# Two attention leads in another order: half projections between maxima, placing sets in one piece

## The chip, the core and the metric

The kernel runs on one core of a Trainium2 chip. The metric is the device time of one execution in microseconds, and lower is better. Before the change it takes 2095.14 us (median of 3 runs, 2093.66 to 2095.36). Engines are named as in the profile: PE multiplies matrices (PEld loads its weights), DVE works on vectors, ACT applies functions, POOL is a slower vector engine, and SP issues transfers.

## The reference

The model has two layers on 2048 tokens of width 128. Each layer starts with an attention or has one inside; two of the attentions have 16 heads of 8 columns each ("small heads") with a rotation of the queries and keys by position. Cut to those:

```python
def _L0_attn_ref(x, wq, bq, wk, bk, wv, bv, wo, bo):
    H = 16
    B, S, E = x.shape
    D = E // H
    ...
    q = q * cos + _rotate_half(q) * sin
    k = k * cos + _rotate_half(k) * sin
    scale = D ** (-0.5)
    scores = jnp.einsum('bhqd,bhkd->bhqk', q, k) * scale
    attn = jax.nn.softmax(scores, axis=-1)
    out = jnp.einsum('bhqk,bhkd->bhqd', attn, v)
```

The second small-head attention (inside `_L1_ffn_ref`) does the same with a causal mask. Around them stand two mixtures of experts and one attention with 8 heads of 128 columns, which the change doesn't touch.

## The kernel before, in words

`small_head_stage` computes one small-head attention; it is called twice, with the prefix a0 and, causal and with the query blocks in reverse order, a1. Queries and keys are cut into 4 blocks of 512 tokens. A stage has a main loop, in which scores, exponentials and products with V follow each other, and ahead of it a **lead**, which makes what the loop needs: KS and QS, the keys and queries of all heads laid out on the partitions as three bf16 terms each, and the first row maxima of the scores.

The lead walks over 8 **operands**, k0, q0, k1, k2, k3, q1, q2, q3 (q3, q2, q1, q0 in a1). One operand goes through this chain:

- PE multiplies the block with the weights and with their rotated twin (`project(s, 0)` and `project(s, 1)`, L491), DVE multiplies each result by its table of cosines or sines (`turn(s, 0)` and `turn(s, 1)`, L751 with a bias, L754 without), and POOL adds the two (`rotate`, L424).
- ACT and POOL split the sum into three bf16 terms: high on ACT (L674), rest on POOL (L429), middle on ACT (L678), low on POOL (`split_low`, L434).
- PE lays the terms out by multiplying with 0/1 matrices: `place_set(s, 0)` and `place_set(s, 1)`, each 12 matmuls (L518) in three rounds of four, into banks 4 to 7 of PSUM. Each set is copied out in two pieces (`evacuate`: ACT L684, L686; for operands 0 and 1 every second piece by DVE, L760, L762).

A **maximum** (`max_item`) is one pair of matmuls into two banks of PSUM (L559, with a mask L528 on the diagonal in a1) and one reduction on DVE (L787). Projections and maxima share two pairs of banks in turn, in the order of `plan.ring`: item n may be written when item n-2 has been read (`wait_slot`). The four banks of the sets are shared by all sets: a set waits until the set before it has been copied out (`wait_copies`), and the first set of operand s waits for its low term.

Step s of the lead (s from 0 to 7) holds the two projections of operand s+2, the two sets of operand s, and maxima: 8 in each of the steps 2 to 5, and 7 items in the steps 6 and 7, of which one is `turn(pk)`, which lays the finished maxima as a row (L538, copied by DVE, L781). Each engine runs its own instructions strictly in the order in which the code issues them. POOL's order for operand s is rest(s), rotate(s+1), low(s): the low term of an operand stands behind the rotation of the next one.

```python
                for s in range(NOP):
                    split_rest(s)
                    if s + 1 < NOP:
                        rotate(s + 1)
                    split_low(s)
```

ACT's order is high(s+1), middle(s+1), then the copies of operand s. In a0, `Opening.cast_masks` turns the identity and the masks into bf16 (four casts, L2341 and L2343) on DVE in step 1; the first `turn(pk)` on PE and the causal masks need them.

Of the kernel before, what the change touches and what calls it, by code (L numbers as in the profile page):

```python
# [18 lines left out]
ALU = mybir.AluOpType  # L19
# [6 lines left out]
BLK = 512  # L26
NB = T // BLK
# [78 lines left out]
EARLY = 2  # L106


class Plan:
# [3 lines left out]
    def __init__(self, causal, order, beyond):  # L113
# [63 lines left out]
    def lay(self, ahead):  # L177
# [10 lines left out]
        return lead  # L188

# [52 lines left out]
def small_head_stage(core, tag, src_T, w, bias, cs, arrived, KS, QS, V, place, kbias, OT, causal, order, beyond,  # L242
# [20 lines left out]
    with ExitStack() as st:  # L263
# [31 lines left out]
        def wait_slot(eng, n):  # L295

            item = plan.ring[n]
            if item[0] == "project":
                eng.wait_ge(turned, 2 * item[1] + item[2] + 1)
# [49 lines left out]
        with nc.Block() as block:  # L349
# [62 lines left out]
            def _(pool):  # L412
# [27 lines left out]
                for s in range(NOP):  # L440
                    split_rest(s)
                    if s + 1 < NOP:
                        rotate(s + 1)
                    split_low(s)
                pool.wait_ge(consts_set, 3)
                for pk in range(NPK):
# [12 lines left out]
                    pool.wait_ge(split_done, pk + 1)  # L459
                    if pk == NPK - 1:  # L460
# [16 lines left out]
            def _(pe):  # L477
# [6 lines left out]
                def project(s, j):  # L484
                    which, n = plan.operands[s]
                    if s < 2 and j == 0:
                        pe.wait_ge(*arrived[which])
                    if "x" in arrived and j == 0:
                        pe.wait_ge(*arrived["x"][n])
                    slot = slot_of(("project", s, j))  # L490
                    pe.matmul(ps[:, 2 * slot, :], w["w" + which + "r" * j][:, :], src_T[:, n * BLK:(n + 1) * BLK],  # L491
# [13 lines left out]
                def place_set(s, v):  # L505
                    which = 0 if plan.operands[s][0] == "k" else 1
                    if v == 0:
# [2021 lines left out]
```

## Time and profile before

| what | value |
|---|---|
| median of 3 runs | 2095.14 us (2093.66 to 2095.36) |
| the profiled execution | 2095.06 us, of which the span from the first to the last instruction is 2093.2 us |
| mean granted clock of PE | 0.926 of 2.4 GHz |
| busy over the span | PE 89%, DVE 74%, ACT 66%, POOL 17% |
| lead of a0 | 7.5 us to the first score at 105.0 us |
| lead of a1 | 1512.2 us to the first score at 1600.2 us |

The span is one execution on the chip as the hardware profiler recorded it. Busy shares are averages over stages with different limits, so a change in the leads is read from the leads alone. "Granted clock" is the mean of the two levels at which PE runs, 1.0 for 2.4 GHz and 0.5 for 1.2 GHz.

### The profile page before, as it was taken

How to read it: one execution, taken by the hardware profiler on the slowest of the kernel's cores; microseconds unless marked ns; L12 is line 12 of the kernel's file. 1: busy time of each engine (PE TensorE's matmuls, PEld its weight loads, DVE VectorE, ACT ScalarE, POOL GpSimd, SP SyncE). 2: the span in 40 equal slices, each digit the busy share in tenths (PEclk: the TensorE clock that was granted, in tenths of full speed). 3: DMA queues.
4: the chain of work that ended last, by engine and by line, in shares of the span. 5: the costliest groups of instructions: out<-in, count | busy, mean ns of one | idle time of the engine just before them, and what ended most of it. 6: DMA issues, size and time to landing. Idle time of an engine off the chain costs nothing. (4 is left out here: it accounts for less than half of the span.)

```text
span 2093.2 us, 40754 instructions
## 1 busy us (share of the span) xinstructions
PE 1853.2 (89%) x16072; PEld 932.8 (45%) x16072; DVE 1551.6 (74%) x2264; ACT 1381.8 (66%) x2565; POOL 365.1 (17%) x522
## 2 busy tenths in 40 slices
PE   6799999999999687748998999999778999999785
PEld 2122222222223276723776776777622333334385
DVE  5899999999996332435786777787578988876544
ACT  2499999999998342325554656666346998888431
POOL 4201000000002322242442121121141000000213
PEclk8699999999999798869999999999877999999797
DMA  5000000000000366600000000000100000000174
GB/s 166 1 3 4 5 9 4 8 6 5 10 7 5 100 229 218 186 24 0 1 1 1 1 1 1 1 1 1 52 0 1 4 5 10 5 12 6 48 263 154
DMA packets 53021, 81.70 MB, mean 39 GB/s; under 512 B 9216, under 2 KB 37888, under 8 KB 52704
## 3 DMA queue, kind: packets, MB, share of 16 engines
q1 hardware_dynamic: 47664, 70.63, 10.8%
q0 software_dynamic: 3072, 6.30, 1.0%
q8 instruction: 128, 2.10, 0.4%
q10 hardware_dynamic: 2096, 2.17, 0.4%
q14 instruction: 61, 0.50, 0.1%
HBM read 64.26 MB, written 12.06 MB: 36 GB/s over the span
## 5 line engine op out<-in xcount | busy, mean ns | idle before, releaser
L787 DVE TENSOR_REDUCE a_mx<-psum 128x2 f32<-128x1024 f32 (+2 forms) x832 | 907.1, 1154 | 78.1 <-PE psum L559 42.0
L713 ACT ACTIVATE a_cs<-psum 128x512 f32<-128x512 f32 (+3 forms) x1664 | 858.4, 572 | 93.3 <-PE psum L528 33.2
L603 PE MATMUL psum<-a_cs,a_V 128*16 128x256 f32 (+1 forms) x6400 | 502.3, 385 | 11.2 <-ACT a_OD L693 8.8
L559 PE MATMUL psum<-a_KS,a_QS 48*128 48x512 bf16 (+3 forms) x1664 | 327.9, 384 | 31.4 <-DVE a_mx L787 28.4
L578 PE MATMUL psum<-a_QS,a_KS 51*128 51x512 bf16 (+3 forms) x1664 | 340.2, 378 | 17.4 <-ACT a_cs L713 12.8
L2083 PE MATMUL psum<-b_VW,b_ST 128*128 128x129 f32 x2176 | 252.5, 277 | 12.9 <-DVE X L2193 12.9
L2083 PEld LDWEIGHTS psum<-b_VW,b_ST 128*128 128x128 f32 x2176 | 248.5, 194 | 14.6 <-DVE X L2193 14.6
L578 PEld LDWEIGHTS psum<-a_QS,a_KS 51*128 51x128 bf16 x1664 | 88.5, 93 | 368.2 <-ACT a_cs L713 319.8
L2064 PE MATMUL psum<-b_GT,AT 128*128 128x512 f32 (+3 forms) x640 | 242.7, 533 | 1.6 <-ACT b_ST L2119 1.6
L603 PEld LDWEIGHTS psum<-a_cs,a_V 128*16 128x16 f32 x6400 | 107.3, 94 | 229.8 <-issue 119.8
L2168 DVE TENSOR_TENSOR b_M<-b_M,b_ST 128x512 f32<-128x512 f32 (+3 forms) x288 | 174.8, 607 | 42.3 <-ACT b_ST L2119 12.4
L2119 ACT ACTIVATE b_ST<-psum 128x512 f32<-128x512 f32 (+1 forms) x320 | 157.3, 535 | 38.3 <-PE psum L2064 37.0
L2064 PEld LDWEIGHTS psum<-b_GT,AT 128*128 128x128 f32 x640 | 122.4, 192 | 135.0 <-issue 114.6
L2126 ACT ACTIVATE b_ST<-b_ST 128x2048 f32<-128x2048 f32 x48 | 91.8, 1911 | 136.9 <-DVE b_ST L2176 136.9
L451 POOL CAST a_mterm<-a_mxr 128x16 bf16<-128x16 f32 x32 | 6.8, 213 | 842.3 <-issue 615.6
L1672 DVE TENSOR_TENSOR e_prod<-e_gate,psum 128x384 f32<-128x384 f32 (+1 forms) x72 | 43.4, 602 | 135.5 <-ACT e_gate L1630 124.0
L559 PEld LDWEIGHTS psum<-a_KS,a_QS 48*128 48x128 bf16 x1664 | 84.2, 94 | 125.0 <-DVE a_mx L787 106.1
L2005 POOL TENSOR_SCALAR_AFFINE_SELECT b_ST<-b_ST 128x128 f32<-128x128 f32 x128 | 69.2, 565 | 367.1 <-ACT b_ST L2119 366.3
L1574 PE MATMUL psum<-e_xT,e_W 128*128 128x128 f32 x876 | 118.2, 290 | 8.0 <-issue 7.0
L2176 DVE TENSOR_TENSOR b_ST<-b_ST,b_row 128x2048 f32<-128x2048 f32 x48 | 107.7, 2285 | 13.5 <-POOL b_row L2013 13.5
L1574 PEld LDWEIGHTS psum<-e_xT,e_W 128*128 128x128 f32 x876 | 112.4, 206 | 8.8 <-issue 7.4
L1630 ACT ACTIVATE e_gate<-psum 128x384 f32<-128x384 f32 (+1 forms) x72 | 38.0, 528 | 116.6 <-PE psum L1574 74.0
(227 smaller groups left out, 1542.1 us busy)
## 6 DMA issues: line engine op xcount, KB each, us to landing
e_W<-in_l_experts SPq DMA_DIRECT2D x45, 576.0 KB
e_W<-in_l_experts SPq DMA_DIRECT2D x21, 768.0 KB, 4.7
yg<-e_yout SPq DMA_DIRECT2D x14, 256.0 KB, 2.8
xg<-zeros SPq DMA_DIRECT2D x2, 1472.0 KB, 9.5
a_cs<-in_rope ACTq DMA_DIRECT2D x4, 512.0 KB, 9.1
a_QS<-a_mrow SPq DMA_DIRECT2D x128, 3.0 KB
a_cs<-in_rope SPq DMA_DIRECT2D x1, 2048.0 KB, 7.9
a_num<-a_OD SPq DMA_DIRECT2D x120, 16.0 KB
```

The source lines that it names most:

```text
L559: mm = pe.matmul(ps[:, 2 * slot + half, 0:width], QS[rows, 2 * p + i, q_cols(qb, qt * P, P)], KS[rows, 2 * p + i, c * BLK:c * BLK + width] ...
L578: mm = pe.matmul(ps[:, plan.bank(entry), c:BLK], KS[rows, 2 * p + i, kt * P:(kt + 1) * P], QS[rows, 2 * p + i, q_cols(qb, c, BLK - c)], st ...
L603: mm = pe.matmul(ps[32 * j:32 * j + 2 * HD, AV_BANK, a:b], V[:, kt, HPP * p + j, :], probs(e, a, b), start=(kt == 0 and half == 0), stop=last,
L713: act.activation(probs(HPP * s + j, c, BLK), ps[:, plan.bank(entry), c:BLK], ACT.Exp, scale=scale).then_inc(exp_done, 1)
L787: dve.tensor_reduce(mx[:, pk % 2, qt, 2 * i:2 * i + 2, c], banks, AX.X, ALU.max).then_inc(max_done, 1)
L1574: mm = pe.matmul(ps[:, 2 * side + n % 2, c * P:(c + 1) * P], weight(j, a, a + P), xT[:, j % 2, :], start=True, stop=True)
L2064: pe.matmul(ps[:, n % S_BANKS, c:BLK], xnT[:, kt * P:(kt + 1) * P], GT[:, a % 3, c:BLK], start=True, stop=True).then_inc(s_ready, 1)
L2083: mm = pe.matmul(ps[:, O_BANK + half, cols], ST[:, plan.at[a][kt // TPB], kt % TPB, i * P:(i + 1) * P], VW[:, kt, h, :], start=(kt == 0 an ...
L2119: act.activation(tile(a, kt), ps[:, n % S_BANKS, c:BLK], ACT.Copy).then_inc(copied, 1)
L2126: act.activation(group, group, ACT.Exp, scale=scale).then_inc(wide_exp, 1)
L2168: dve.tensor_tensor(M[:, a % 2, c:], M[:, a % 2, c:], tile(a, kt), ALU.max).then_inc(max_done, 1)
L2176: dve.tensor_tensor(group, group, row[:, a % 2, :].unsqueeze(1).broadcast_to([P, TPB, BLK]), ALU.subtract).then_inc(wide_sub, 1)
```

## The change

Both stages issue their lead from a list per step, `order_of_lead`, which PE and DVE follow. Operands 0 to 3 are projected whole as before; for operands 4 to 7 each projection is cut into two halves of 256 columns, each with its own matmul, its own place in the ring and its own turn on DVE. In steps 3 to 5 a step is: set 0, a maximum, half, maximum, half, two maxima, set 1, a maximum, half, maximum, half, two maxima. Step 2 begins with two maxima and has its sets behind the pairs of halves. In step 1 the sets and the two whole projections alternate. In the last two steps, which project nothing, three items follow each set. POOL splits the first pack's maxima (`maxima(0)`) ahead of low(7) instead of behind it, and takes over the four mask casts, behind low(4). The rotation of an operand waits for the last of its turns, as before.

```diff
+WHOLE = 4
+BETWEEN = 3
...
-        self.ring = [("project", s, j) for s in range(2) for j in range(2)]
-        for s, mine in enumerate(self.lead):
-            if s + 2 < len(self.operands):
-                self.ring += [("project", s + 2, 0)] + mine[:1] + [("project", s + 2, 1)] + mine[1:]
-            else:
-                self.ring += mine
+        self.opened = [("project", s, j, 0) for s in range(2) for j in range(2)]
+        self.order_of_lead = [self.lead_order(s, mine) for s, mine in enumerate(self.lead)]
+        self.ring = self.opened + [item for row in self.order_of_lead for item in row if item[0] != "set"]
...
+    def parts(self, s):
+
+        return 1 if s < WHOLE else 2
+
+    def turned(self, s, j, h):
+
+        return sum(2 * self.parts(a) for a in range(s)) + self.parts(s) * j + h + 1
+
+    def lead_order(self, s, mine):
+
+        ahead = [("project", s + 2, j, h) for j in range(2) for h in range(self.parts(s + 2))] if s + 2 < len(self.operands) else []
+        first, second = ([("set", v, t) for t in range(TERMS)] for v in range(2))
+        if s == 0:
+            return ahead + first + second
+        if s == 1:
+            return first + ahead[:1] + second + ahead[1:]
+        out, left = [], list(mine)
+
+        def deal(n, *group):
+            out.extend(group)
+            out.extend(left[:n])
+            del left[:n]
+
+        if not ahead:
+            deal(BETWEEN, *first)
+            deal(BETWEEN, *second)
+            return out + left
+        if s == 2:
+            deal(2)
+        half = len(ahead) // 2
+        for n, group in enumerate((first, second)):
+            if s > 2:
+                deal(1, *group)
+            for token in ahead[n * half:(n + 1) * half]:
+                deal(1, token)
+            if s == 2:
+                deal(1, *group)
+            elif len(left) > half * (1 - n):
+                deal(1)
+        return out + left
...
-                    pool.wait_ge(turned, 2 * (s + 1))
+                    pool.wait_ge(turned, plan.turned(s, 1, plan.parts(s) - 1))
...
-                for s in range(NOP):
-                    split_rest(s)
-                    if s + 1 < NOP:
-                        rotate(s + 1)
-                    split_low(s)
-                pool.wait_ge(consts_set, 3)
-                for pk in range(NPK):
+                def maxima(pk):
...
+                for s in range(NOP):
+                    split_rest(s)
+                    if s == 3 + plan.chunks(order[0]):
+                        maxima(0)
+                    if s + 1 < NOP:
+                        rotate(s + 1)
+                    split_low(s)
+                    if opening and s == NB:
+                        opening.cast_masks(pool)
+                pool.wait_ge(consts_set, 3)
+                for pk in range(NPK):
+                    if pk:
+                        maxima(pk)
...
-                def project(s, j):
+                def project(s, j, h):
+                    wide = BLK // plan.parts(s)
...
-                    pe.matmul(ps[:, 2 * slot, :], w["w" + which + "r" * j][:, :], src_T[:, n * BLK:(n + 1) * BLK],
+                    slot = slot_of(("project", s, j, h))
+                    a = n * BLK + h * wide
+                    pe.matmul(ps[:, 2 * slot, 0:wide], w["w" + which + "r" * j][:, :], src_T[:, a:a + wide],
...
-                def place_set(s, v):
+                def place_term(s, v, t):
...
+                    if v == 0 and t == 0:
                         pe.wait_ge(low, s + 1)
-                    if v:
+                    if v and t == 0:
                         wait_copies(pe, s, 2 * v - 1)
-                    elif s:
+                    elif s and t == 0:
                         wait_copies(pe, s - 1, NU - 1)
-                    else:
+                    elif t == 0:
                         pe.wait_ge(v_done, NB)
-                    for t in range(TERMS):
-                        for i, u in enumerate(SETS[v]):
-                            rows = slice(32 * i, 32 * (i + 1))
-                            mm = pe.matmul(ps[:, 4 + i, :], place[rows, which, t, u, :],
-                                           terms[rows, s % 2, t, :], start=(t == 0), stop=(t == TERMS - 1))
...
-                    mine = plan.lead[s]
-                    half = (len(mine) + 1) // 2
-                    if s + 2 < NOP:
-                        project(s + 2, 0)
-                    for item in mine[:1]:
-                        max_item(item)
-                    if s + 2 < NOP:
-                        project(s + 2, 1)
-                    place_set(s, 0)
-                    for item in mine[1:half]:
-                        max_item(item)
-                    place_set(s, 1)
-                    for item in mine[max(1, half):]:
-                        max_item(item)
+                    for item in plan.order_of_lead[s]:
+                        if item[0] == "project":
+                            project(*item[1:])
+                        elif item[0] == "set":
+                            place_term(s, item[1], item[2])
+                        else:
+                            max_item(item)
...
+                    t = (t1, t2)[j][:, s % 2, h * wide:(h + 1) * wide]
...
-                    mine = plan.lead[s]
-                    if s + 2 < NOP:
-                        turn(s + 2, 0)
-                    for item in mine[:1]:
-                        max_item(item)
-                    if s + 2 < NOP:
-                        turn(s + 2, 1)
-                    for v in range(NU):
-                        if plan.by_vector(s, v):
-                            evacuate(s, v)
-                    if opening and s == 1:
-                        opening.cast_masks(dve)
-                    for item in mine[1:]:
-                        max_item(item)
+                    for item in plan.order_of_lead[s]:
+                        if item[0] == "project":
+                            turn(*item[1:])
+                        elif item[0] != "set":
+                            max_item(item)
+                        elif item[2] == TERMS - 1 and plan.by_vector(s, 2 * item[1] + 1):
+                            evacuate(s, 2 * item[1] + 1)
...
-    def cast_masks(self, dve):
+    def cast_masks(self, pool):
-        dve.tensor_copy(core.identb[:, :], core.ident[:, :]).then_inc(self.cast, 1)
+        pool.tensor_copy(core.identb[:, :], core.ident[:, :]).then_inc(self.cast, 1)
```

PE around step 3, before: L491 is a projection (wq, wqr are the weights of the queries and their rotated twin), L518 x12 one set, and two L559 one maximum.

```order
L491 MATMUL psum<-AT,a_wq 128x512
L559 MATMUL psum<-a_KS,a_QS 128x512 x2
L491 MATMUL psum<-AT,a_wqr 128x512
L518 MATMUL psum<-a_terms,place 128x512 x12
L559 MATMUL psum<-a_KS,a_QS 128x512 x6
L518 MATMUL psum<-a_terms,place 128x512 x12
L559 MATMUL psum<-a_KS,a_QS 128x512 x8
```

The same of the changed kernel, from the second set of operand 2 to the first set of operand 4 (L567 is a set, L609 a maximum, L541 a projection).

```order
L567 MATMUL psum<-a_terms,place 128x512 x12
L609 MATMUL psum<-a_KS,a_QS 128x512 x2
L567 MATMUL psum<-a_terms,place 128x512 x12
L609 MATMUL psum<-a_KS,a_QS 128x512 x2
L541 MATMUL psum<-AT,a_wq 128x256
L609 MATMUL psum<-a_KS,a_QS 128x512 x2
L541 MATMUL psum<-AT,a_wq 128x256
L609 MATMUL psum<-a_KS,a_QS 128x512 x4
L567 MATMUL psum<-a_terms,place 128x512 x12
...
L541 MATMUL psum<-AT,a_wqr 128x256
L609 MATMUL psum<-a_KS,a_QS 128x512 x4
L567 MATMUL psum<-a_terms,place 128x512 x12
```

Before, both projections of an operand stood at the start of a step, and behind them a set, three maxima, the other set and four maxima, before the next step began. Now the last half projection stands two maxima ahead of the next step's first set, and the second set of operand 2 stands one maximum ahead of the first set of operand 3.

DVE in one of the steps 3 to 5, before: L751 is a turn, L787 the reduction of a maximum.

```order
L751 SCALAR_TENSOR_TENSOR e_N<-psum,a_bq,a_cs 128x512
L787 TENSOR_REDUCE a_mx<-psum 128x2
L751 SCALAR_TENSOR_TENSOR e_N<-psum,a_bqr,a_cs 128x512
L787 TENSOR_REDUCE a_mx<-psum 128x2 x7
```

The same in the changed kernel (L796 is a turn, L832 a reduction).

```order
L796 SCALAR_TENSOR_TENSOR e_N<-psum,a_bq,a_cs 128x256
L832 TENSOR_REDUCE a_mx<-psum 128x2
L796 SCALAR_TENSOR_TENSOR e_N<-psum,a_bq,a_cs 128x256
L832 TENSOR_REDUCE a_mx<-psum 128x2 x3
L796 SCALAR_TENSOR_TENSOR e_N<-psum,a_bqr,a_cs 128x256
L832 TENSOR_REDUCE a_mx<-psum 128x2
L796 SCALAR_TENSOR_TENSOR e_N<-psum,a_bqr,a_cs 128x256
L832 TENSOR_REDUCE a_mx<-psum 128x2 x3
```

DVE has two turns more in each of these steps, and the last of them moved from the third to the tenth place.

POOL in the changed kernel from rest(4) to rest(5): L469 is rest, L464 the rotation, L474 low.

```order
L469 TENSOR_TENSOR e_N<-e_N,a_terms 128x512
L464 TENSOR_TENSOR e_N<-e_N 128x512
L474 TENSOR_TENSOR a_terms<-e_N,a_terms 128x512
L2379 CAST identb<-ident 128x128
L2381 CAST ident<-mask_stage 128x256
L2381 CAST neg<-mask_stage 128x256
L2381 CAST neg2t<-mask_stage 128x256
L469 TENSOR_TENSOR e_N<-e_N,a_terms 128x512
```

The casts are new there; rest, rotation and low stand in the same order as before.

## Rows read from the trace of the kernel before

**Rows 1.** Stretches of both leads and a loop: length; busy PE, PEld, DVE, ACT, POOL; PEclk.
```profile
33.20:106.80 73.60, 51.55 (x258) 11.38 (x256) 60.19 (x60) 31.08 (x37) 17.33 (x18) 0.64 0.00 1
1535.00:1601.70 66.70, 48.81 (x302) 12.73 (x300) 53.48 (x56) 30.67 (x36) 17.24 (x18) 0.68 0.00 1
105.00:700.00 595.00, 580.48 (x6141) 164.52 (x6137) 560.04 (x577) 563.33 (x1050) 45.88 (x96) 0.99 0.03 7
```

**Rows 2.** Groups on DVE, 33.2 to 106.8 us: busy, mean ns | idle before.
```profile
L787 DVE TENSOR_REDUCE a_mx<-psum 128x2 f32<-128x1024 f32 x45 | 52.1, 1216 | 6.2 <-PE psum L559 6.1
L751 DVE SCALAR_TENSOR_TENSOR e_N<-psum,a_bq,a_cs 128x512 f32<-128x512 f32 x3 | 2.3, 752 | 3.5 <-issue 3.5
L751 DVE SCALAR_TENSOR_TENSOR e_N<-psum,a_bqr,a_cs 128x512 f32<-128x512 f32 x3 | 2.2, 750 | 3.1 <-PE psum L491 3.1
...
L762 DVE CAST a_QS<-psum 128x1024 bf16<-128x1024 f32 x1 | 1.2, 1223 | 1.0 <-PE psum L518 1.0
L751 DVE SCALAR_TENSOR_TENSOR e_N<-psum,a_bkr,a_cs 128x512 f32<-128x512 f32 x1 | 0.8, 751 | 0.6 <-PE psum L491 0.6
```

**Rows 3.** Groups on DVE, 1535 to 1601.7 us.
```profile
L787 DVE TENSOR_REDUCE a_mx<-psum 128x2 f32<-128x1024 f32 (+3 forms) x45 | 47.5, 1112 | 5.8 <-PE psum L559 3.3 <-PE psum L528 2.4
L754 DVE TENSOR_TENSOR e_N<-psum,a_cs 128x512 f32<-128x512 f32 x8 | 5.5, 690 | 7.3 <-PE psum L491 3.9 <-issue 3.3
...
L781 DVE CAST a_mrow<-psum 12x512 bf16<-12x512 f32 x1 | 0.7, 680 | 0.2 <-PE psum L538 0.2
```

**Rows 4.** Timeline of DVE in a0's lead: start, us, instruction [idle before].
```profile
33.27 0.22 DVE L2341 CAST identb<-ident 128x128 bf16<-128x128 f32 x1
...
34.97 0.74 DVE L751 SCALAR_TENSOR_TENSOR e_N<-psum,a_bk,a_cs 128x512 f32<-128x512 f32 x1
...
62.55 0.75 DVE L751 SCALAR_TENSOR_TENSOR e_N<-psum,a_bq,a_cs 128x512 f32<-128x512 f32 x1 [1.15 <-issue]
63.22 1.22 DVE L787 TENSOR_REDUCE a_mx<-psum 128x2 f32<-128x1024 f32 x1
65.47 0.75 DVE L751 SCALAR_TENSOR_TENSOR e_N<-psum,a_bqr,a_cs 128x512 f32<-128x512 f32 x1 [1.04 <-PE psum L491]
67.28 8.01 DVE L787 TENSOR_REDUCE a_mx<-psum 128x2 f32<-128x1024 f32 x7 [1.05 <-PE psum L559]
76.44 0.75 DVE L751 SCALAR_TENSOR_TENSOR e_N<-psum,a_bq,a_cs 128x512 f32<-128x512 f32 x1 [1.16 <-issue]
```

**Rows 5.** Timeline of PE in step 4 of a0's lead.
```profile
63.36 2.07 PE L491 MATMUL psum<-AT,a_wqr 128*128 128x512 f32 x2 [0.36 <-DVE e_N L751]
65.37 1.47 PE L518 MATMUL psum<-a_terms,place 32*128 32x512 bf16 x12
66.77 0.68 PE L559 MATMUL psum<-a_KS,a_QS 48*128 48x512 bf16 x4
68.56 0.39 PE L559 MATMUL psum<-a_KS,a_QS 48*128 48x512 bf16 x2 [1.11 <-DVE a_mx L787]
```

**Rows 6.** Groups of the whole span by shape, DVE and POOL.
```profile
L2168 DVE TENSOR_TENSOR b_M<-b_M,b_ST 128x512 f32<-128x512 f32 x192 | 132.9, 692 | 30.8 <-ACT b_ST L2119 12.4 <-POOL b_ST L2005 5.7
L2168 DVE TENSOR_TENSOR b_M<-b_M,b_ST 128x256 f32<-128x256 f32 x32 | 13.6, 425 | 3.3
L2332 POOL CAST place<-ident 128x64 bf16<-128x64 f32 x24 | 4.4, 237 | 8.1 <-DMA ident<-in_ident 8.1
L424 POOL TENSOR_TENSOR e_N<-e_N 128x512 f32<-128x512 f32 x16 | 20.2, 1264 | 50.9 <-DVE e_N L754 25.5 <-DVE e_N L751 25.1 <-issue 0.3
```

**Rows 7.** Timeline of POOL in step 4 of a0's lead.
```profile
66.30 1.26 POOL L424 TENSOR_TENSOR e_N<-e_N 128x512 f32<-128x512 f32 x1 [6.56 <-DVE e_N L751]
67.52 1.15 POOL L434 TENSOR_TENSOR a_terms<-e_N,a_terms 128x512 bf16<-128x512 f32 x1
```

**Rows 8.** Timeline of PE in step 2 of a1's lead.
```profile
1539.84 0.83 PE L518 MATMUL psum<-a_terms,place 32*128 32x512 bf16 x12 [0.17 <-ACT a_KS L684]
1540.60 0.39 PE L559 MATMUL psum<-a_KS,a_QS 48*128 48x512 bf16 x2
1541.54 0.61 PE L559 MATMUL psum<-a_KS,a_QS 48*128 48x512 bf16 x2 [0.55 <-DVE a_mx L787]
```

**Rows 9.** Timeline of ACT in step 3 of a0's lead.
```profile
52.84 2.12 ACT L684 ACTIVATE a_KS<-psum,kbias 128x1024 bf16<-128x1024 f32 x2 [6.46 <-PE psum L518]
```

More of the change, by code:

```diff
@@ L503, in values @@
                     mm.then_inc(v_ready, 1)
-                def place_set(s, v):
+                def place_term(s, v, t):
                     which = 0 if plan.operands[s][0] == "k" else 1
-                    if v == 0:
+                    if v == 0 and t == 0:
                         pe.wait_ge(low, s + 1)
-                    if v:
+                    if v and t == 0:
                         wait_copies(pe, s, 2 * v - 1)
-                    elif s:
+                    elif s and t == 0:
                         wait_copies(pe, s - 1, NU - 1)
-                    else:
+                    elif t == 0:
                         pe.wait_ge(v_done, NB)
-                    for t in range(TERMS):
-                        for i, u in enumerate(SETS[v]):
-                            rows = slice(32 * i, 32 * (i + 1))
-                            mm = pe.matmul(ps[:, 4 + i, :], place[rows, which, t, u, :],
-                                           terms[rows, s % 2, t, :], start=(t == 0), stop=(t == TERMS - 1))
-                            if t == TERMS - 1 and i % 2:
-                                mm.then_inc(place_ready, 1)
+                    for i, u in enumerate(SETS[v]):
+                        rows = slice(32 * i, 32 * (i + 1))
+                        mm = pe.matmul(ps[:, 4 + i, :], place[rows, which, t, u, :],
+                                       terms[rows, s % 2, t, :], start=(t == 0), stop=(t == TERMS - 1),
+                                       skip_group_check=True)
+                        if t == TERMS - 1 and i % 2:
+                            mm.then_inc(place_ready, 1)
                 def mask(banks, cols, neg, ready, each):
@@ L627, in _ @@
                     for j in range(2):
-                        project(s, j)
+                        project(s, j, 0)
                     for g in range(2):
@@ L739, in _, with turn @@
             def _(dve):
-                def turn(s, j):
+                def turn(s, j, h):
                     which, n = plan.operands[s]
-                    if j == 0:
+                    wide = BLK // plan.parts(s)
+                    if j == 0 and h == 0:
                         dve.wait_ge(*arrived["cs"][n])
-                    k = plan.number[("project", s, j)]
+                    k = plan.number[("project", s, j, h)]
                     dve.wait_ge(max_ready, k + 1)
@@ L747, in turn @@
                         dve.wait_ge(low, s - 1)
-                    t, name = (t1, t2)[j], "b" + which + "r" * j
-                    src, by = ps[:, 2 * (k % 2), :], cs[:, j, n * BLK:(n + 1) * BLK]
+                    name = "b" + which + "r" * j
+                    t = (t1, t2)[j][:, s % 2, h * wide:(h + 1) * wide]
+                    src, by = ps[:, 2 * (k % 2), 0:wide], cs[:, j, n * BLK + h * wide:n * BLK + (h + 1) * wide]
                     if bias:
-                        dve.scalar_tensor_tensor(out=t[:, s % 2, :], in0=src, scalar=bias[name][:, 0:1],
+                        dve.scalar_tensor_tensor(out=t, in0=src, scalar=bias[name][:, 0:1],
                                                  in1=by, op0=ALU.add, op1=ALU.mult).then_inc(turned, 1)
                     else:
-                        dve.tensor_tensor(t[:, s % 2, :], src, by, ALU.mult).then_inc(turned, 1)
+                        dve.tensor_tensor(t, src, by, ALU.mult).then_inc(turned, 1)
                 def evacuate(s, v):
@@ L816, in _ @@
                     for j in range(2):
-                        turn(s, j)
+                        turn(s, j, 0)
                 dve.wait_ge(consts_set, 3)
```

11 lines of the change are left out of this document (5 added, 6 removed).

## The prediction

> **What bounds the kernel now.** I read the busy time by stretch first. In the first main loop PE works 580 of 595 us, ACT 563 and DVE 560 [rows 1]: whatever makes the loop start earlier or later moves everything behind it by as much, and the change leaves the loops alone. So only the two leads count. In them nothing is full: DVE, the busiest, works 60.2 of 73.6 us and 53.5 of 66.7 us, and PE's clock is granted at 0.64 and 0.68 on average, so PE runs at 2.4 GHz for 28% and 36% of the time and at 1.2 GHz for the rest.
>
> DVE reads every projection and every maximum, in one fixed order, so a lead lasts as long as DVE's work in it plus DVE's idle time. The groups by line give the idle time. In a0 it is 6.2 + 3.5 + 3.1 + 0.6 = 13.4 us (the 1.0 in front of the copy of a_QS lies before the stretch) [rows 2], in a1 5.8 + 7.3 + 0.2 = 13.3 us [rows 3]. The timeline shows where it is: an ordinary step lasts 76.44 - 62.55 = 13.89 us and has three gaps, of 1.15, 1.04 and 1.05 us: in front of each turn and in front of the second maximum [rows 4]. PE shows why: the projection from 63.36 and the set from 65.37 stand back to back for 3.4 us at the low level, while DVE has at most one maximum left to read [rows 5].
>
> **The change, part by part: work.** The four casts leave DVE: from 33.27 to the next turn's start at 34.97, 1.70 us less in a0 [rows 4]. Eight turns in each lead become sixteen halves. The trace has no half turn. Its nearest rows are a tensor_tensor of 512 columns at 692 ns and one of 256 at 425 ns: two halves are 0.16 us longer than a whole [rows 6]. Starts on DVE stand 0.08 closer than lengths (the turn at 62.55 lasts 0.75, the next starts after 0.67 [rows 4]), so a1, whose turn has this form, pays 0.08 a turn, 0.6 in all. a0's turn with a bias is 0.75 long; less the same 0.27 for 256 columns a half is 0.48, and a turn pays 2 x 0.40 - 0.67 = 0.13, in all 1.0. Bounds are no cost at all and 0.4 us for each of the eight extra instructions, 0 to 3.2 a lead; I take the rows. Work changes by -0.7 in a0 and +0.6 in a1.
>
> The Trainium skill, page "VectorE: DVE Perf Modes", section "The TRN2 errata — SBUF-src ops pay a fixed extra latency per instruction", speaks against halves too: reading PSUM costs 120 cycles of 0.96 GHz beside the columns, so eight more instructions would be an estimated 1.0 us in either lead, 2.0 where I have 1.6.
>
> **Idle time that goes.** All three gaps of an ordinary step go, since no whole projection and set stand in one piece any more; I count the 13.4 and 13.3 us as removed and price every gap of the new order. Each is worked out with PE at either level.
>
> **The wait for low (steps 4, 5 and 6).** POOL's order is rest(s), rotate(s+1), low(s). So set 0 of step s, which waits for low(s), can't start before the last half turn of operand s+1 is done, and that one now stands two maxima ahead of this set. From the rows: the turn ends at 65.47 + 0.75 = 66.22; the rotation starts 0.08 later at 66.30, low 1.22 after that at 67.52, and lasts 1.15 [rows 7], together 2.45 us. Then a set takes 0.76 at the high level (1539.84 to 1540.60 [rows 8]) or 1.40 at the low one (65.37 to 66.77 [rows 5]), and the maximum behind it 0.39 or 0.61 [rows 8]. With about 0.1 for the steps between engines that is 3.7 or 4.55 us. DVE has two maxima to read meanwhile, 2 x 1.16 (52.1 us for 45 [rows 2]) from 0.08 before the turn's end: 2.24. It idles for 1.4 or 2.3 us. What is queued behind the waiting set on PE is every later maximum and half. Before, the same chain ran under seven maxima and cost nothing. Three times: 4.3 or 6.9.
>
> **The wait for the copies (step 3).** Set 0 of operand 3 stands one maximum behind set 1 of operand 2 and uses the same four banks. ACT's two copies last 2.12 [rows 9]: set, copies, set, maximum are 0.76 + 0.1 + 2.12 + 0.76 + 0.39 = 4.1, or 1.40 + 0.1 + 2.12 + 1.40 + 0.61 = 5.6, against the same 2.24 of cover: 1.9 or 3.4.
>
> **The halves.** DVE reads a half turn in 0.40, and PE makes the maximum behind it in 0.39 or 0.61 from the moment the half turn starts, because its banks are free only then. With 0.1 between engines DVE idles 0.1 or 0.3 after each half; half projections, 1.0 long at the low level (half of 2.07 [rows 5]) plus the weights, add a little where they stand behind one maximum. Nothing at all is the lower bound, 0.4 each the gap of a whole maximum less a half turn; I take 0.2 and 0.45 with the halves' part, for each of 16: 3.2 or 7.1.
>
> **The tail (steps 6 and 7).** The row turn waits for DVE's and POOL's small steps as now; 0.5, or at the low level with sets against maxima 1.2.
>
> **Hidden parts.** The casts on POOL aren't in the trace; between four times 0.24 and four times 1.26 us [rows 6], 1 to 5 us. POOL idles 6.56 us in front of a rotation [rows 7], so they cost nothing; without that cover rest(5) and set 0 of operand 5 would be up to 5 us late, once. The first pack's split ahead of low(7) has two sets and four maxima to hide in.
>
> **The sum.** The new order idles 4.3 + 1.9 + 3.2 + 0.5 = 9.9 us a lead with PE always at 2.4 GHz and 6.9 + 3.4 + 7.1 + 1.2 = 18.6 with PE always at 1.2 GHz. Which share will it get? Before, the high level follows the dense run of projection, set and two maxima (63.36 to 67.4): the maximum at 68.56 takes 0.39 instead of 0.61 [rows 5]. The new order breaks these runs up and lets PE wait for low once in a step, so I expect no more than the 28% and 36% of now, and take a quarter: 18.6 - 0.25 x 8.7 = 16.4 us. That is +3.0 in a0 and +3.1 in a1; with the work -0.7 and +0.6 the leads grow by 2.3 and 3.7, in all 6.0 us. The profiled execution takes 2095.06, the median of the runs is 0.08 above it, so I predict 2101. About 0.2%, 4.2 us, is what a measurement of this kernel can tell from no change; the forecast lies just outside.
>
> **The rivals.**
> *PE is granted the high level throughout (faster).* Work on PE is spread evenly, and if that kept the clock up, the leads would take 2 x 9.9 - 26.7 - 0.1 = -7.0 us: 2088. The sum is 10.4 - 17.4 x share, so it turns at a share of 60%. Against it: PE makes no more columns than now, and 28% and 36% is what they bring [rows 1]. Chance 0.13. The Trainium skill, page "TensorE: Matmul & The Clock Gate", section "A second HAM failure mode: psum-queue depth-cycling", says that a PE that idles briefly again and again between groups while PSUM banks are cycled swings between both levels; by that rule this rival falls, and the 0.64 and 0.68 agree.
> *The gaps only change places (no change).* The projections' gaps (13.3 a lead) and those of low and the copies are of one size; with a share between 36% and 84% the sum is within 4.2 us: 2091 to 2099, by 45% 2097.6. For it: 36% is what a1 has now. Chance 0.27.
> *PE stays at the low level throughout (slower still).* The new order has no run of projection, set and maxima left, and if nothing else raises the clock, the sum is +10.4: 2105.5. Against it: maxima and sets still come in pairs. Chance 0.15.
>
> **How the numbers follow.** My forecast, a share of 10 to 35%, has 0.45 and by itself 2099.4 to 2103.7. With the low rival, slower is 0.60; no change 0.27; faster 0.13. The range drops half of either end rival: from 2090, above the 2088 of the high level, to 2107, which takes in 2105.5 and the 1 to 2 us by which the half turns may cost more than their rows.
>
> **What would show it.** In the changed profile: DVE's gaps in front of the second of two maxima go, and one gap of 1.4 to 2.3 us stands in front of the first maximum of steps 4, 5 and 6, behind a low that ends 2.45 us after the last half turn; a gap of 1.9 to 3.4 stands there in step 3, released by ACT's copies; PEclk of the leads is at or below 0.64. I am wrong if an ordinary step is well under 13.9 us, if half turns are longer than 0.5, or if PEclk is above 0.8.

## The result, and the profile after

The changed kernel takes 2104.32 us, median of 14 runs (2098.99 to 2110.5), against 2094.22 us for the kernel before, median of 14 runs beside them. The ratio is 1.0043, 95% interval [1.0031, 1.0055]: 9.0 us slower, 6.5 to 11.5. The forecast was 2101 in a range of 2090 to 2107, and slower with 0.60. The profiled execution took 2102.81 us, with a span of 2100.5.

Nearly all of it is in the two leads. To the clearing of the output bank behind the lead, a0 grew from 86.27 to 87.55 us (from the first turn of operand 2) and a1 from 87.40 to 94.42 (from the first turn of operand 0): 8.3 us. DVE's busy time from the first maximum of step 2 to that clearing, before (columns as in [rows 1]):

```profile
35.63:106.93 71.30, 51.45 (x257) 11.48 (x257) 57.78 (x55) 30.16 (x35) 16.14 (x17) 0.62 0.00 1
1535.61:1601.80 66.19, 48.74 (x301) 12.78 (x302) 52.87 (x55) 30.41 (x36) 17.07 (x18) 0.67 0.00 1
```

and after:

```profile
33.01:107.89 74.88, 57.09 (x275) 15.61 (x275) 61.02 (x64) 31.33 (x37) 20.68 (x24) 0.58 0.00 1
1534.46:1607.16 72.70, 57.63 (x319) 17.32 (x320) 55.85 (x64) 31.05 (x36) 19.43 (x20) 0.59 0.00 1
```

The stretches are not quite alike: before, the first turn of operand 4 (0.66 us of a0, 0.60 of a1) stands ahead of the first maximum, and in the changed kernel behind it. With this turn counted before too, DVE works 2.6 us more in a0 (61.0 against 58.4) and 2.4 more in a1 (55.9 against 53.5). It idles 13.9 instead of 13.5 and 16.9 instead of 13.3. PE's clock fell to 0.58 and 0.59, so PE ran at 2.4 GHz for a sixth of the time.

The groups on DVE that answer to [rows 2, 3], in the same two stretches:

```profile
L832 DVE TENSOR_REDUCE a_mx<-psum 128x2 f32<-128x1024 f32 x45 | 53.4, 1220 | 12.9 <-PE psum L609 12.3
L796 DVE SCALAR_TENSOR_TENSOR e_N<-psum,a_bq,a_cs 128x256 f32<-128x256 f32 x6 | 2.9, 484 | 0.0
...
L832 DVE TENSOR_REDUCE a_mx<-psum 128x2 f32<-128x1024 f32 (+3 forms) x45 | 49.0, 1115 | 13.4 <-PE psum L609 10.8 <-PE psum L578 2.4
L799 DVE TENSOR_TENSOR e_N<-psum,a_cs 128x256 f32<-128x256 f32 (+1 forms) x17 | 7.5, 439 | 2.8 <-PE psum L541 2.2 <-POOL a_terms L474 0.3
```

The idle time has moved from the turns to the maxima, as forecast. The second half of an ordinary step of a0, up to the first maximum of the next, on DVE (compare [rows 4]):

```profile
55.76 0.48 DVE L796 SCALAR_TENSOR_TENSOR e_N<-psum,a_bqr,a_cs 128x256 f32<-128x256 f32 x1
56.39 1.23 DVE L832 TENSOR_REDUCE a_mx<-psum 128x2 f32<-128x1024 f32 x1
57.56 0.48 DVE L796 SCALAR_TENSOR_TENSOR e_N<-psum,a_bqr,a_cs 128x256 f32<-128x256 f32 x1
58.33 2.36 DVE L832 TENSOR_REDUCE a_mx<-psum 128x2 f32<-128x1024 f32 x2 [0.28 <-PE psum L609]
62.60 1.23 DVE L832 TENSOR_REDUCE a_mx<-psum 128x2 f32<-128x1024 f32 x1 [1.92 <-PE psum L609]
```

and what stands behind the 1.92, on POOL and on PE (compare [rows 5, 7]):

```profile
58.13 1.26 POOL L464 TENSOR_TENSOR e_N<-e_N 128x512 f32<-128x512 f32 x1 [10.30 <-DVE e_N L796]
59.34 1.15 POOL L474 TENSOR_TENSOR a_terms<-e_N,a_terms 128x512 bf16<-128x512 f32 x1
...
57.67 1.04 PE L609 MATMUL psum<-a_KS,a_QS 48*128 48x512 bf16 x4 [0.15 <-DVE a_mx L832]
60.55 1.47 PE L567 MATMUL psum<-a_terms,place 32*128 32x512 bf16 x12 [1.84 <-POOL a_terms L474]
61.95 0.61 PE L609 MATMUL psum<-a_KS,a_QS 48*128 48x512 bf16 x2
```

The last half turn ends at 58.04, the rotation at 59.39, low at 60.49, the set at 62.02. PE waits 1.84 us, DVE 1.92. The step lasts 14.37 us, and PE stands at the low level throughout.

At step 3 it is ACT's copies: set 0 on PE ("issue" here hides a wait) starts at 46.18, when the copies from 43.96 have ended:

```profile
43.96 2.12 ACT L727 ACTIVATE a_KS<-psum,kbias 128x1024 bf16<-128x1024 f32 x2 [3.30 <-PE psum L567]
...
46.18 1.47 PE L567 MATMUL psum<-a_terms,place 32*128 32x512 bf16 x12 [1.72 <-issue]
...
48.23 1.23 DVE L832 TENSOR_REDUCE a_mx<-psum 128x2 f32<-128x1024 f32 x1 [2.50 <-PE psum L609]
```

### The profile page after: what moved, and what is told of

Its sections match the earlier page's. It is cut to its first block and busy times, and to the rows that moved or that the text cites. A ratio compares the mean times of both kernels' runs of the same rounds, so it can differ in the third digit from the quotient of the medians.

```text
span 2100.5 us, 40850 instructions
## 1 busy us (share of the span) xinstructions
PE 1863.3 (89%) x16104; PEld 938.1 (45%) x16104; DVE 1555.0 (74%) x2276; ACT 1381.9 (66%) x2565; POOL 363.8 (17%) x526
## 3 DMA queue, kind: packets, MB, share of 16 engines
q1 hardware_dynamic: 47664, 70.63, 10.8%
## 5 line engine op out<-in xcount | busy, mean ns | idle before, releaser
L832 DVE TENSOR_REDUCE a_mx<-psum 128x2 f32<-128x1024 f32 (+2 forms) x832 | 910.1, 1154 | 94.7 <-PE psum L609 56.8
L609 PE MATMUL psum<-a_KS,a_QS 48*128 48x512 bf16 (+3 forms) x1664 | 332.4, 391 | 18.4 <-DVE a_mx L832 14.5
L2206 DVE TENSOR_TENSOR b_M<-b_M,b_ST 128x512 f32<-128x512 f32 (+3 forms) x288 | 175.1, 608 | 42.9 <-ACT b_ST L2157 12.7
L609 PEld LDWEIGHTS psum<-a_KS,a_QS 48*128 48x128 bf16 x1664 | 84.7, 94 | 115.4 <-DVE a_mx L832 88.4
L2214 DVE TENSOR_TENSOR b_ST<-b_ST,b_row 128x2048 f32<-128x2048 f32 x48 | 107.7, 2285 | 13.5 <-POOL b_row L2051 13.5
```

The source lines that it names most:

```text
L609: mm = pe.matmul(ps[:, 2 * slot + half, 0:width], QS[rows, 2 * p + i, q_cols(qb, qt * P, P)], KS[rows, 2 * p + i, c * BLK:c * BLK + width] ...
L832: dve.tensor_reduce(mx[:, pk % 2, qt, 2 * i:2 * i + 2, c], banks, AX.X, ALU.max).then_inc(max_done, 1)
L2206: dve.tensor_tensor(M[:, a % 2, c:], M[:, a % 2, c:], tile(a, kt), ALU.max).then_inc(max_done, 1)
L2214: dve.tensor_tensor(group, group, row[:, a % 2, :].unsqueeze(1).broadcast_to([P, TPB, BLK]), ALU.subtract).then_inc(wide_sub, 1)
```

## The experiments

All were timed against the kernel before. A **lead** is here the stretch from the first turn of operand 2 (a1: of operand 0) to the clearing of the bank; a **step** runs from the start of its first maximum on DVE to that of the next. Both come from one profiled execution, the ratio from all runs. Each edit is against the changed kernel unless said otherwise.

| kernel | median us | ratio [95%] | leads a0, a1 | step 2 | step 3 | step 4 |
|---|---|---|---|---|---|---|
| before | 2094.22 | 1 | 86.3, 87.4 | 13.6, 12.1 | 14.0, 13.9 | 13.9, 13.8 |
| changed | 2104.32 | 1.0043 [1.0031, 1.0055] | 87.6, 94.4 | 15.2, 15.6 | 14.4, 14.3 | 14.4, 14.2 |
| low first | 2092.43 | 0.9992 [0.998, 1.0005] | 83.6, 88.2 | 14.2, 14.2 | 12.5, 12.5 | 12.6, 12.4 |
| whole | 2081.06 | 0.9928 [0.9913, 0.9943] | 76.8, 82.5 | 11.0, 11.5 | 11.3, 11.3 | 12.9, 12.5 |
| low first, whole | 2080.87 | 0.9933 [0.9914, 0.9953] | 79.0, 82.6 | 10.8, 10.7 | 13.0, 10.7 | 12.9, 12.7 |
| before, casts on POOL | 2088.56 | 0.9972 [0.9959, 0.9984] | 83.8, 87.3 | 12.2, 12.1 | 14.5, 14.4 | 14.9, 13.9 |
| low first, step 2 redealt | 2090.84 | 0.9977 [0.9964, 0.9989] | 81.6, 86.8 | 11.5, 11.4 | 12.7, 12.5 | 12.6, 12.4 |
| low first, whole, halves on PE | 2082.83 | 0.9945 [0.9926, 0.9965] | 78.6, 82.6 | 10.9, 10.7 | 11.3, 10.7 | 12.9, 12.7 |
| low first, whole, halves on DVE | 2090.6 | 0.9972 [0.9957, 0.9987] | 80.3, 86.3 | 11.1, 11.9 | 11.6, 12.9 | 12.9, 12.8 |
| before, casts on POOL, low first | 2098.9 | 1.0015 [1.0004, 1.0027] | 86.0, 90.0 | 12.2, 12.1 | 14.5, 14.4 | 14.9, 14.4 |
| low late | 2093.66 | 0.9997 [0.9985, 1.0009] | 82.0, 88.8 | 14.6, 15.6 | 12.5, 12.5 | 12.5, 12.4 |
| low late, whole | 2079.54 | 0.9932 [0.9914, 0.9949] | 77.7, 82.5 | 11.0, 11.0 | 12.9, 11.1 | 11.7, 12.5 |
| low late, step 2 redealt | 2093.61 | 0.999 [0.9979, 1.0] | 80.0, 90.4 | 11.9, 15.3 | 12.7, 12.5 | 12.6, 12.0 |
| operand 4 whole | 2094.02 | 0.999 [0.9978, 1.0002] | 82.8, 90.6 | 11.0, 11.5 | 13.6, 14.3 | 14.4, 14.2 |

The sum of the two leads, less the 173.7 us of before, agrees with each ratio's difference within 3.3 us, so the leads are in the main what the edits change. Each lead is one execution: the a1 leads of the four kernels with whole turns lie within 0.1 us of each other, the a0 leads within 2.2, so less than that is not told apart in a0.

**Low ahead of the rotation.**

```diff
+                    split_low(s)
                     if s + 1 < NOP:
                         rotate(s + 1)
-                    split_low(s)
```

> The changed kernel with POOL's order rest(s), low(s), rotate(s+1): low no longer stands behind the rotation that waits for the next operand's last half turn; halves, sets and the order on PE and DVE stay. Theory (the wait for low carries the slowdown): DVE's three gaps of 1.92, 1.92, 1.64 us in a0 and 1.84, 1.73, 1.39 us in a1, 10.4 us in all, shrink to the 0.4 us or so that a set needs ahead of a maximum, so 8 us come back: 2096, within 2 us of the kernel before the change. Rival, the halves: the gaps behind the sixteen half turns of each lead hold most of the cost, and other waits take the place of low's: 2100 to 2104. Rival, the clock: the leads are slow because PEclk fell from 0.64 and 0.68 to 0.58; then an order on POOL changes less than 2 us unless PEclk rises.

It takes 10.7 us off the changed kernel (ratios 0.9992 and 1.0043), more than the 8 forecast. Steps 3 and 4 fall to about 12.5, and the set follows its maxima at once:

```profile
57.05 1.04 PE L609 MATMUL psum<-a_KS,a_QS 48*128 48x512 bf16 x4 [0.15 <-DVE a_mx L832]
58.02 1.47 PE L567 MATMUL psum<-a_terms,place 32*128 32x512 bf16 x12
59.42 0.61 PE L609 MATMUL psum<-a_KS,a_QS 48*128 48x512 bf16 x2
```

The wait for low is real, and in a0's steps 3 and 4 it is the wait alone, since PE's clock hardly moved there. These steps in the changed kernel:

```profile
48.23:62.60 14.37, 11.93 (x49) 3.42 (x49) 11.40 (x13) 5.01 (x6) 4.47 (x7) 0.50 0.01 2
62.60:76.97 14.37, 11.93 (x49) 3.42 (x49) 11.39 (x12) 6.34 (x8) 3.76 (x4) 0.50 0.00 1
```

and with low first:

```profile
47.60:60.06 12.46, 11.52 (x48) 3.10 (x48) 11.33 (x12) 5.39 (x6) 4.17 (x8) 0.51 0.00 1
60.06:72.64 12.58, 11.98 (x48) 3.42 (x48) 11.43 (x12) 5.38 (x6) 4.08 (x4) 0.50 0.01 2
```

Over the whole lead, behind the first maximum of step 2, the clock went from 0.58 to 0.60 in a0, but from 0.59 to 0.69 in a1, so there a part of the gain may be the clock's.

**Whole projections, and both.** `WHOLE = 8` instead of 4; then with low first.

> The changed kernel with WHOLE = 8: every projection and its turn in one piece again, everything else as in the change. An ordinary step then reads set 0, maximum, projection, two maxima, set 1, maximum, projection, four maxima, so the last turn of the next operand stands four maxima ahead of set 0 instead of two. By the rows of the prediction the chain turn, rotate, low, set, maximum lasts 3.7 to 4.55 us and four maxima cover 4.6: the wait for low goes as well (8 to 10 us in all). Theory (low's wait carries it, the halves are about even: sixteen gaps of 0.3 against eight of about 1.0, work 1.6 less): 2093 to 2096. Rival, the halves carry it: 2088 to 2092, since both go. Rival, the clock: PEclk stays at 0.58 and the time at 2100 or above.

> Both edits: low ahead of the next rotation, and whole projections. Against the run with low first alone it prices the halves without any wait for low: theory (halves about even) within 2 us of it, 2094 to 2096; rival (halves cost more than the work of 1.6 us): 4 us or more below it. Against the run with whole projections alone it tells whether four maxima hide low's chain: theory, yes, within 1.5 us of it; if low's wait was left there, 3 us or more below it.

Whole projections give 24 us back, more than either theory said, and low first adds nothing to them. So four maxima do hide low's chain; but with low's wait already gone, whole projections are worth another 12 us, where I had expected none. In the leads it is 10.1: 6.9 in step 2 (14.2 against 10.8 and 10.7), 2.1 in steps 6 and 7, 1.8 in a1's step 3, and 0.7 the other way in the rest. In steps 3 to 5 a step with whole projections is shorter only where PE's clock is higher. Step 3 with both edits, a0 and a1:

```profile
44.01:57.01 13.00, 10.39 (x45) 2.51 (x45) 10.74 (x11) 6.50 (x8) 5.24 (x8) 0.63 0.00 1
1527.89:1538.55 10.66, 6.87 (x44) 1.80 (x44) 10.43 (x12) 6.57 (x8) 4.15 (x5) 1.00 0.00 0
```

At 0.63 it is no shorter than the 12.5 of low first with halves at 0.51; why the clock differs between a0 and a1 is not settled.

**The casts alone, in the kernel before.**

> The kernel before with one part of the change alone: the four mask casts go from DVE to POOL, behind low(4). Theory: DVE's 1.70 us between 33.27 and 34.97 go and nothing takes their place, POOL idles 6.56 us in front of its next rotation: 2092.5, 1.7 us less. Rival: the maxima that follow waited for PE anyway (gaps of 1.0 to 1.15 us there), and the casts only filled such a gap: 2094.2, no change.

The edit is that of the change, without its order. The leads lose 2.5 us in a0 and 0.1 in a1, about as the theory wants (1.7 and none); the time loses 5.9 [3.4, 8.6]. In its profiled execution, at 2082.2 us the shortest of twelve, the stretch between the leads is 10.2 us shorter than before (last section); that the rest lies there in the other executions too is not shown.

**Step 2 dealt anew, halves kept.** The dealing is written out as words (p a half projection, m a maximum, S a set); low first stays in, and of the dealing only step 2 differs from the change:

```diff
+            words = "m m p m p S0 m p m p S1 m m m" if s == 2 else "S0 m p m p m m S1 m p m p m m"
```

> Low first and halves as in the run with low first alone; only step 2 is dealt in another order: two maxima, half, maximum, half, set 0, maximum, half, maximum, half, set 1, three maxima. So set 1 of operand 2 stands three maxima ahead of set 0 of operand 3 and its copies instead of one. Theory (the copies' wait at step 3 is the second cost, and the halves' cost sits in step 2): step 2, from its first maximum to that of step 3, falls from 14.2 us in both leads to the 12.5 of an ordinary step, DVE's gap of 1.80 us there to about 0.4: 3 to 3.5 us less than the run with low first alone, 2089. Rival, the halves cost the same in every step through PE's clock and starts: step 2 stays above 13.5 and the time within 1.5 us of 2092.4.

Step 2 fell by 2.7 us in each lead, even below 12.5, but later steps gave some back (a1's step 5 grew from 9.3 to 10.6). The leads lost 3.3 us, the time 3.1 by the ratios, 1.6 by the medians: in favour of the theory, but not sharp.

**Halves on one engine at a time.** Both on low first with whole projections: PE makes operands 4 to 7 in two matmuls back to back, or DVE reads them in two turns back to back.

```diff
+                    for g in range(2 if s >= 4 else 1):
+                        size = BLK // 2 if s >= 4 else BLK
```

> Low first and whole turns, but PE makes each projection of operands 4 to 7 in two matmuls of 256 columns that stand back to back in one bank; DVE reads them in one turn. It prices PE's part of the halves alone. By the rows a half projection lasts 1.22 us at the low level, two of them 0.37 more than the 2.07 of a whole one. Theory: the turns stand behind a gap of about 0.8 us that PE sets, so 0.37 times eight a lead reach the path: up to 6 us in both, 2083 to 2087 against 2081. Rival: the second half's start lies under the first, or the gaps take it: within 2 us of 2081.

> Low first and whole projections, but DVE reads each of operands 4 to 7 in two turns of 256 columns that stand back to back. It prices DVE's part of the halves alone. By the rows two halves cost 0.13 us more than a whole with the bias (a0) and 0.08 without (a1): 1.6 us in all, 2082.5 against 2081. Rival: a second instruction that reads PSUM costs more in its place than its row shows, 0.4 us each: 6 us, 2087.

On PE two halves in a row cost what a whole one does, 2.07 us; the 1.22 of a half that stands alone is not half the price of a pair:

```profile
56.61 2.07 PE L543 MATMUL psum<-AT,a_wq 128*128 128x256 f32 x4
```

The time, 2082.8 us, is within 2 us of 2081, and the leads are within 0.5 us of those without halves, as the rival has it. On DVE a pair costs 0.88 with the bias (whole: 0.75) and 0.76 without (0.69), the 0.13 and 0.07 that the rows gave:

```profile
59.20 0.88 DVE L799 SCALAR_TENSOR_TENSOR e_N<-psum,a_bq,a_cs 128x256 f32<-128x256 f32 x2 [0.83 <-PE psum L541]
...
1540.74 0.76 DVE L802 TENSOR_TENSOR e_N<-psum,a_cs 128x256 f32<-128x256 f32 x2 [1.09 <-issue]
```

By these rows it is 1.6 us in all; yet this kernel is 8 us slower than the one with whole turns by the ratios, 4.9 of it in the leads. Its rows show no longer instruction; single steps ran 1 to 2 us longer with PE at a lower clock (a1's step 3 took 12.9 us at 0.63 against 10.7 at 1.00). Why PE got that level is not settled.

**The control: low first in the old order.** The kernel before with the casts on POOL and low first.

> The order before the change, with the casts on POOL and low ahead of the next rotation: the control for low first. Theory: in the old order set 0 waits for nothing of low, since the chain turn, rotation, low ran under seven maxima; low first then changes less than 2 us against the run with the casts alone (2088.6). Rival: low first helps whatever the order (an earlier middle and high on ACT): 5 us or more below it.

Neither theory nor rival: it is 9 us slower than with the casts alone. Steps 2 to 4 are alike but for 0.5 us, as the theory says, but the stretch up to step 2 grew by 2.3 us in a0 and 2.2 in a1. (Of the latter 1.1 is in doubt: by so much the same stretch of a1 differs between the kernel before and the one with the casts on POOL, though the casts don't touch it.) The leads make 5.0 of the 9; the rest lies between them. In the opening the next operand's turns are ready early, and POOL, ahead of low, waits for ACT's middle term:

```profile
21.74 1.15 POOL L429 TENSOR_TENSOR e_N<-e_N,a_terms 128x512 f32<-128x512 f32 x1 [0.74 <-ACT a_terms L676]
23.63 1.15 POOL L434 TENSOR_TENSOR a_terms<-e_N,a_terms 128x512 bf16<-128x512 f32 x1 [0.74 <-ACT a_terms L680]
24.74 1.26 POOL L424 TENSOR_TENSOR e_N<-e_N 128x512 f32<-128x512 f32 x1
```

**Low first from operand 3 on ("low late"), with halves, whole, and redealt; and operand 4 alone whole** (`WHOLE = 5`).

```diff
+                    if s >= 3:
+                        split_low(s)
                     if s + 1 < NOP:
                         rotate(s + 1)
-                    split_low(s)
+                    if s < 3:
+                        split_low(s)
```

> The changed kernel with low ahead of the next rotation only from operand 3 on; operands 0 to 2 keep the old order on POOL. Theory: in the opening POOL is on the path and low first cost it 2.3 us in each lead (from the first turn to the first maximum of step 2, the two kernels with the old order on PE and DVE), later it only removes the wait for low. So steps 3 to 5 fall from 14.3 to 12.5 us as with low first throughout, and the stretch up to step 2 stays at that of the changed kernel: 1 to 2.5 us less than with low first throughout, 2090 to 2091. Rival: the opening's 2.3 us are the clock's and come here too: 2092.4.

> The same order on POOL with whole projections throughout. Theory: four maxima cover low's chain already, so low late changes nothing there, and the opening costs nothing: within 2 us of the 2081 of whole projections alone, leads of 159 us together. Rival: the 0.2 to 0.4 us gaps in front of the first maximum of a step are low's: 2 us less, 2079.

> Halves kept, both waits taken away: low first from operand 3 on, and step 2 dealt so that three maxima stand behind set 1. Theory (the two waits are the whole cost of the change, the halves themselves cost little): step 2 at 11.5 us, steps 3 and 4 at 12.5, the opening as in the changed kernel: 5 us less than low first throughout, 2086 to 2088. Rival (the halves cost by themselves, through PE's lower level): steps stay at the 12.5 that PE at the low level gives while whole projections reach 11, and the time stays 5 us or more above the 2081 of whole projections. Both may hold; a time at or below 2083 would speak against the rival.

> The changed kernel with WHOLE = 5: only operand 4 is projected and turned in one piece, so only step 2 changes (three maxima behind set 1 instead of one, no halves); operands 5 to 7 keep halves and the wait for low. Theory (step 2 is the second place of the cost): step 2 falls from 15.2 and 15.6 us to 11 to 11.5, steps 3 and 4 stay at 14.3: 8 us less than the changed kernel, 2096. Rival (every half costs alike): a quarter of the 12.4 us that whole projections gave with low first, 3 us: 2101.

Low late gives 9.6 us back by the ratio and 11.1 in the leads; the opening is spared in a0 (12.1 us up to step 2, against 13.9), but a1's step 2 is longer again (15.6 us at a clock of 0.67, against 14.2 at 0.88), and it is no faster than low first throughout, where I had expected 1 to 2.5 us less. With whole projections low late changes nothing, 2079.5 against 2081.1, which fits the theory and the rival alike. Operand 4 whole gives 11.1 by the ratio, 8.6 in the leads, nearly all of it in step 2: the copies' wait and the halves there, with PE's clock at 1.00 and 0.90 instead of 0.79 and 0.67. In a0 five maxima follow each other without a gap, the fifth of them the first of step 3, in front of which the changed kernel had 2.50 us:

```profile
39.62 5.75 DVE L832 TENSOR_REDUCE a_mx<-psum 128x2 f32<-128x1024 f32 x5
45.29 0.47 DVE L796 SCALAR_TENSOR_TENSOR e_N<-psum,a_bq,a_cs 128x256 f32<-128x256 f32 x1
```

Both together, and whole throughout, give 23.2 by the ratio and 21.7 in the leads. Of the latter the two places are 19.7, each by its own run; if they add up, 2.1 is left for the halves of operands 5 to 7, which no run shows by itself. The redealt step 2 misses its forecast: in a1 it lasted 15.3. That order puts a half projection and a set in one piece, and with PE at the low level they show twice:

```profile
1533.54 1.23 DVE L825 TENSOR_REDUCE a_mx<-psum 128x2 f32<-128x1024 f32 x1 [1.52 <-PE psum L602]
...
1538.56 3.49 DVE L825 TENSOR_REDUCE a_mx<-psum 128x2 f32<-128x1024 f32 x3 [1.52 <-PE psum L602]
```

The same order in the same step of a1 took 11.4 us with low first throughout, with PE at 2.4 GHz nearly all the time; so the miss goes with the clock. The step with low late, and then with low first:

```profile
1527.18:1542.43 15.25, 12.73 (x61) 3.54 (x61) 11.02 (x13) 6.53 (x8) 7.05 (x6) 0.58 0.00 1
```

```profile
1532.28:1543.67 11.39, 7.80 (x60) 2.67 (x60) 10.75 (x14) 6.01 (x7) 5.86 (x5) 0.99 0.00 1
```

So it doesn't tell whether halves could do as well as whole projections; no order with halves tried here did.

The version with whole projections, with or without low late, beats the kernel before by 0.7% and the changed one by 1.1%. Its leads with low late, from the first maximum of step 2 to the clearing:

```profile
32.55:97.83 65.28, 49.47 (x259) 11.71 (x259) 58.56 (x56) 31.43 (x37) 21.02 (x24) 0.69 0.00 1
1523.13:1584.07 60.94, 46.03 (x303) 12.46 (x304) 53.42 (x56) 31.17 (x37) 19.80 (x20) 0.77 0.00 1
```

DVE idles 6.7 and 7.5 us there, half as long as before the change.

## Why the prediction was right, and where it was off

**The wait for low: right in place and size.** Forecast 4.3 to 6.9 us a lead; the three gaps measure 1.92 + 1.92 + 1.64 = 5.5 in a0 and 1.84 + 1.73 + 1.39 = 5.0 in a1, and taking the wait away from operand 3 on shortened the leads by 5.5 and 5.6. A gap is 1.92 at the low level and not 2.3, because the two maxima that cover it begin 0.3 us late behind the half turn, a gap that the sum had once more under the halves.

**The wait for the copies: right.** Forecast 1.9 to 3.4; the gaps are 2.50 and 1.64. With the halves of step 2 it is worth 8.6 us in both leads (operand 4 whole), against about 3.0 of copies, 1.5 of idle time and 0.25 of work a lead in my terms, 9.5. The copies' wait alone is shown by the redealt step 2 with low first: 2.7 and 2.8 us of the step.

**Idle time in all.** Taken 16.4 a lead; measured 13.9 and 16.9. The halves' gaps were taken too large: a0's step 4, with PE at the low level, idles 2.98 us, of which 1.06 are left beside the wait for low, 0.26 for each of four halves, where I had 0.45 (and 16 x 0.45 is 7.2, not the 7.1 of the sum). Of the 3.0 that a1 has more, 1.2 are in its step 5, where six of the eight maxima are narrow and cover less: gaps of 0.77, 0.56 and 0.44 us stand there, where I counted every maximum as 1.16. Another 1.0 is in steps 6 and 7.

**The clock.** I took a quarter at the high level, and it was a sixth: by my sum 17.2 instead of 16.4. Of the rivals the high level throughout is refuted by the 0.58; the gaps did not only change places; the result lies between the forecast and the low rival's 2105.5. The Trainium skill, page "TensorE: Matmul & The Clock Gate", section "A second HAM failure mode: psum-queue depth-cycling", has the clock swing between its two levels where PE idles briefly between groups. The trace agrees in so far as every lead here has a mean between the levels, 0.58 and 0.59 in the changed kernel, 0.69 and 0.77 with whole projections and low late; but a0 stays at 0.58 with low late and halves, so the wait for low by itself does not set the level there.

**The term that was mis-sized: DVE's work.** I had +1.0 in a0 and +0.6 in a1 for the halves; with the same turns counted, busy time rose by 2.6 and 2.4. I priced a half at the distance of two starts, 0.40 us, because back to back DVE's instructions overlap by 0.08. But in the new order most halves and many maxima stand ahead of a gap, and there an instruction takes its whole length. The turns rose from 6.0 to 7.7 us in a0 and from 5.5 to 6.8 in a1 (without the one whole turn of 0.7 that its group of 17 still holds), and the same 45 maxima, with nearly the same mean of one, from 52.1 to 53.4 and from 47.5 to 49.0; together that is 0.4 more than the rise, because a half still overlaps the maximum ahead of it. With this work in the sum the forecast would have been 1.6 + 1.8 = 3.4 us higher, 2104.4. That this is the measured time is partly luck: in both leads together idle time came out 2.1 us below what I took, and a1's stretch up to step 2, for which the sum had no term, came out 1.1 us longer (about as much as two profiles of the same code differ there).

The halves as such are priced rightly where they stand back to back: 0.13 and 0.07 a pair. Apart, two halves are 2 x 0.48 - 0.75 = 0.21 and 2 x 0.42 - 0.69 = 0.15 longer than a whole. The Trainium skill, page "VectorE: DVE Perf Modes", section "The TRN2 errata — SBUF-src ops pay a fixed extra latency per instruction", gives 120 cycles of 0.96 GHz for a source in PSUM, 0.125 us an instruction; the trace agrees only roughly, between 0.07 and 0.21.

**The casts: right in the lead.** 1.70 us forecast, 2.5 measured in a0's lead; on POOL they last 1.3 together and delay nothing that is waited for: rest(5) starts as much later, but the rotation behind it waits 9.62 us for its turns.

**What I did not ask.** I compared the new order with the old one, not with itself without halves. The new order with whole projections is worth 14.3 us in the leads, 2.6 of them the casts'; the halves, by leaving one or two maxima where three or four would stand, turned that into a loss of 8.3.

## What to carry to other kernels

When work is cut finer to fill gaps, count how many covering instructions are left between the last piece and what waits for it: here two maxima (2.24 us) instead of four in front of a chain of 4.5 us left 10.4 us of waits in both leads, more than the 8.3 by which the leads grew. Look at where on a helper engine the late result is queued: low stood behind a rotation that it did not need, and moving it was worth 11 us late in the leads and cost some 2.5 us in their opening (13.9 against 12.1 us in a0, 22.4 against 21.7 in a1). Price an instruction that stands alone by its whole length, not by its distance to the next one.

## What the runs showed that I had not expected

**Two half projections back to back cost nothing extra on PE** (2.07 us, as the whole one), though one standing alone lasts 1.22.

**The stretch between the leads has no fixed length.** From a0's clearing to a1's first turn it lasts 1396 to 1397 us in two of the fourteen profiles and 1402 to 1409, spread evenly, in the others. The edits don't touch it, and other executions of the two kernels with the short stretch are up to 13.5 us longer than the profiled ones. PE's clock there differs from the first 100 us behind a0 on, in the kernel before and in the one with the casts alone:

```profile
719.13:819.13 100.00, 76.81 (x527) 69.34 (x528) 33.99 (x106) 33.64 (x65) 17.22 (x19) 0.84 0.70 227
919.13:1019.13 100.00, 87.74 (x302) 46.57 (x303) 58.27 (x120) 53.51 (x106) 27.99 (x41) 0.91 0.00 1
```

```profile
715.69:815.69 100.00, 77.92 (x571) 71.04 (x572) 35.52 (x110) 35.76 (x70) 17.21 (x19) 0.88 0.72 235
915.69:1015.69 100.00, 90.99 (x321) 48.95 (x322) 59.21 (x110) 53.45 (x105) 26.55 (x40) 0.94 0.00 1
```

What decides it is open. It is a reason why differences of 3 us between two kernels here are read from the leads and not from the medians.
